# First weight loads on ScalarE's queue, a later place for the low-rank products, and products of constants ahead of the first projection

### What does this kernel compute?

```python
mod = (silu(c) @ wmod).reshape(8, 6, 1, 128)
sa, ca, ga, sb, cb, gb = (mod[:, k] for k in range(6))
h = layernorm(x) * (1 + ca) + sa            # x: 8 x 512 x 128
xz = einsum('btd,ed->bte', h, W_in)         # 256 outputs: xc and z
xc, z = split(xz, 2)
xconv = three_tap_convolution(xc, conv_w)   # along the tokens
xs = silu(xconv)
x_dbl = xs @ W_x.T                          # 64 low-rank, 16 B, 16 C
dt = softplus(x_dbl[..., :64] @ W_dt.T + b_dt) + 1e-5
A = exp(-exp(A_log) * dt[..., None]);  Bx = B * dt * xs
s_t = A_t * s_(t-1) + Bx_t                  # 16 states for each feature
y = (C @ W_C.T) * s.sum(-1) + D_param * xs
x = x + ga * (y @ W_out.T) * silu(z)        # then the feed-forward block
```

### Which lines change?

The loads of the square matrices and of the convolution rows move from the sync engine's queue to ScalarE's, behind those of `cols` and `wmod`. TensorE gets 14 products of a constant 128x128 matrix with itself ahead of the modulation products, and 6 more between the transposes of the first sequence and its projection; their result is never read. The low-rank products come behind the first projection instead of ahead of it. ScalarE's first modulation waits for the third of VectorE's modulation steps instead of for the last ones.

```diff
--- before.py
+++ after.py
@@ -53,6 +53,7 @@
 N_COLS = _at
 
 CHUNKS = T // 128
+FILL_BEFORE, FILL_AFTER = 14, 6
 
 X_LOADS = [(0, 1), (1, 2), (2, 4), (4, 6), (6, 8)]
 XN_BANKS = 3
@@ -248,8 +249,6 @@
             load_x(1)
             load(ident_sb[:], ident, ld_ident)
             load_x(2)
-            load(conv_rep[:], conv_rows.partition_broadcast(128), ld_conv)
-            load(wsq_sb[:], wsq, ld_wsq)
             load(wlow_sb[:], wlow, ld_wlow)
             load_x(3)
             load_x(4)
@@ -309,6 +308,11 @@
                     pe.wait_ge(zs_done, b - 1)
                 nc.tensor.matmul(bank[:, 6 + b % 2, :], w_z, seq(h1_all, b), start=True, stop=True).then_inc(z_mm, 1)
 
+            def occupy(n):
+
+                for _ in range(n):
+                    nc.tensor.matmul(bank[:, 7, 0:128], mean_mat[:], mean_mat[:], start=True, stop=True)
+
             def modulation_products():
                 pe.wait_ge(ld_wmod, 16)
                 pe.wait_ge(cond_done, 1)
@@ -334,11 +338,14 @@
                 pe.wait_ge(b_copied, 1)
                 nc.tensor.matmul(prep, m_dt[:], seq(xs_all, 0), start=True, stop=True).then_inc(dt_mm, 1)
 
+            pe.wait_ge(cen_set, 1)
+            occupy(FILL_BEFORE)
             modulation_products()
             pe.wait_ge(ld_ident, 16)
             transposes(0)
+            occupy(FILL_AFTER)
+            project_x(0)
             low_rank()
-            project_x(0)
             transposes(1)
             project_z(0)
             project_x(1)
@@ -503,6 +510,8 @@
         def _(act):
             act.dma_start(cols_sb[:], cols).then_inc(ld_cols, 16)
             act.dma_start(wmod_sb[:], wmod).then_inc(ld_wmod, 16)
+            act.dma_start(wsq_sb[:], wsq).then_inc(ld_wsq, 16)
+            act.dma_start(conv_rep[:], conv_rows.partition_broadcast(128)).then_inc(ld_conv, 16)
             act.wait_ge(ld_cols, 16)
             nc.scalar.activation(c_silu[:], col("c", 0, BATCH), ACT.Silu).then_inc(cond_done, 1)
 
@@ -588,7 +597,8 @@
                 act.wait_ge(a_exp_done, 1)
                 nc.scalar.activation(a_neg[:], a_pos[:], ACT.Copy, scale=-1.0).then_inc(a_ready, 1)
 
-            act.wait_ge(mod_done, 2)
+
+            act.wait_ge(mod_step, 3)
             modulate(0)
             silu_x(0)
             modulate(1)
```

### What did one profiled run look like?

How to read it: one execution, slowest core, us unless ns; L and a number is a source line. 1 busy time by engine, 2 the same in 40 slices (tenths; PEclk the granted TensorE clock), 3 DMA queues, 4 the chain that set the end, 5 groups by cost and what they waited for, 6 DMA issues and landing times.

```text
span 324.5 us, 2678 instructions
## 1 busy us (share of the span) xinstructions
PE 276.0 (85%) x624; PEld 112.5 (35%) x624; DVE 250.6 (77%) x339; ACT 215.7 (66%) x342; POOL 226.6 (70%) x129
## 2 busy tenths in 40 slices
PE   3799963252679998998999899999989998998995
PEld 3435310010124433443443344344334433443442
DVE  4677489986799899989989998999899899532000
ACT  1037999856379769958875975787587668434432
POOL 1425703999399989998998999899899978800000
PEclk9999977555679999999999999999999999999999
DMA  8966800972317423651652273345325000000000
GB/s 217 347 275 194 328 2 19 326 252 65 130 66 264 136 107 111 210 190 65 213 187 86 99 258 133 128 158 219 109 98 195 1 0 32 1 0 2 32 0 32
DMA packets 16048, 42.88 MB, mean 132 GB/s; under 512 B 1632, under 2 KB 6112, under 8 KB 15904
## 3 DMA queue, kind: packets, MB, share of 16 engines
q1 hardware_dynamic: 15744, 42.29, 38.5%
q10 hardware_dynamic: 288, 0.42, 0.4%
HBM read 40.34 MB, written 2.36 MB: 132 GB/s over the span
## 4 chain that ended last, share of the span: by engine, by line
PE 50%; DVE 19%; ACT 16%; issue 7%; POOL 3%; DMA 2%; SPq 1%; DVEq 0%; ACTq 0%; POOLq 0%
PE bank L436 15%; PE bank L448 14%; DVE s_ring L859 11%; DVE bu_ring L843 6%; ACT bank L571 4%; PE bank L403 3%; PE bank L421 3%; PE bank L404 2%; PE bank L416 2%; PE bank L408 2%; DMA wlow_sb<-in_wlow 2%; PE bank L392 2%; ACT h L646 2%; POOL s_sum L978 2%; ACT bank L634 1%
## 5 line engine op out<-in xcount | busy, mean ns | idle before, releaser
L859 DVE TENSOR_TENSOR_SCAN s_ring<-bank,bu_ring 128x512 f32<-128x512 f32 x128 | 148.4, 1206 | 3.4 <-ACT bank L571 3.1
L965 POOL TENSOR_TENSOR s_acc<-s_acc,s_ring 128x1024 f32<-128x1024 f32 x40 | 94.2, 2356 | 12.2 <-DVE s_ring L859 10.8
L448 PE MATMUL bank<-g_ring,w_sb 128*128 128x512 f32 x192 | 98.7, 596 | 1.5 <-ACT g_ring L654 1.5
L571 ACT ACTIVATE bank<-dt_all,a_neg 128x512 f32<-128x512 f32 x128 | 86.0, 686 | 17.9 <-DVE s_ring L859 17.8
L436 PE MATMUL bank<-h,w_sb 128*128 128x512 f32 x192 | 97.1, 592 | 0.0
L654 ACT ACTIVATE g_ring<-bank,cols_sb 128x512 f32<-128x512 f32 x96 | 65.7, 684 | 44.2 <-PE bank L436 44.1
L945 POOL TENSOR_TENSOR bu_ring<-b_rep,u_two 128x1024 f32<-128x1024 f32 x24 | 56.4, 2351 | 0.1
L448 PEld LDWEIGHTS bank<-g_ring,w_sb 128*128 128x128 f32 x192 | 35.8, 190 | 50.0 <-issue 39.7
L436 PEld LDWEIGHTS bank<-h,w_sb 128*128 128x128 f32 x192 | 36.5, 190 | 45.9 <-issue 44.2
L843 DVE TENSOR_TENSOR bu_ring<-b_rep,bank 128x1024 f32<-128x1024 f32 x40 | 47.5, 1205 | 0.0
L965 POOL TENSOR_TENSOR s_acc<-s_ring 128x1024 f32<-128x1024 f32 x8 | 18.8, 2352 | 17.1 <-DVE s_ring L859 17.1
(11 more groups left out here) (101 smaller groups left out, 263.6 us busy)
## 6 DMA issues: line engine op xcount, KB each, us to landing
b_rep<-b_dram SPq DMA_DIRECT2D x64, 512.0 KB, 4.5
x_res<-in_xT SPq DMA_DIRECT2D x1, 2048.0 KB, 12.4
outT<-out_sb SPq DMA_DIRECT2D x8, 256.0 KB, 2.1
s_ring<-in_x SPq DMA_DIRECT2D x3, 512.0 KB, 7.7
w_sb<-in_w SPq DMA_DIRECT2D x2, 768.0 KB, 11.3
s_ring<-in_x SPq DMA_DIRECT2D x2, 256.0 KB, 4.0
wmod_sb<-in_wmod ACTq DMA_DIRECT2D x1, 384.0 KB, 3.9
b_dram<-b_sb SPq DMA_DIRECT2D x8, 32.0 KB, 1.7
```

Source lines behind the costliest of these rows:

```text
L448: nc.tensor.matmul(net_out, w2_sb[:, e, m], g_ring[:, n % G_RING], start=False, stop=(t == TILES - 1)).then_inc(net_mm, 1)
L571: nc.scalar.activation(bank[:, q % A_RING, :], dt_all[:, i], ACT.Exp, scale=a_neg[:, n:n + 1]).then_inc(decay_done, 1)
L859: nc.vector.tensor_tensor_scan(s_ring[:, group % S_RING, n % PAIR], bank[:, q % A_RING, :], bu_ring[:, group % BU_RING, n % PAIR], 0.0, AL ...
L965: nc.gpsimd.tensor_tensor(s_acc[:], first, s_ring[:, (GROUPS * i + g) % S_RING], ALU.add).then_inc(added, 1)
```

### What were the times without the change?

| | before |
|---|---|
| median of 3 runs | 326.35 us (325.9 to 327.22) |
| profiled execution, its own time | 326.33 us |
| profiled execution, span of the core | 324.5 us |
| TensorE matmul busy | 276.0 us (85%) |
| VectorE busy | 250.6 us (77%) |
| ScalarE busy | 215.7 us (66%) |
| GpSimd busy | 226.6 us (70%) |

### What did the forecast say?

The prediction took TensorE's order to bound the first 18 us and VectorE to limit downstream. The projection's 4.1 us, less some small returning waits, was booked as 3.7 us, giving 322.6 us, range 321.2 to 325.6.

### Faster or slower?

Faster: a run takes 0.79% less time than it did.

The changed kernel takes 324.15 us (median of 20 runs, 322.54 to 327.3) against 326.5 us (median of 20, 325.47 to 329.74). The ratio is 0.9921, with a 95% interval of 0.99 to 0.9943, so 1.9 to 3.3 us were saved.

What follows compares the result with a forecast made beforehand.

Steps and rivals of the forecast that it cites:

- The same product takes half nine microseconds later, so the engine ran at the low level: First projection before the change: products of 2.00, 1.70 and 1.70 us against 0.86 later, read as 1.2 GHz until about 17.5 us.
- 14 products from 1.0 to 7.0 us, modulation products pushed back, partly returned: Start of TensorE's work: 14 added products at 0.43 us each delay the modulation products almost 2 us; a faster clock returns part.
- Projection over at 13.6 instead of 17.7, 4.1 us: First projection on TensorE: no wait for low-rank weights ahead, products 2.6 instead of 5.4 us, so it ends 4.1 us earlier.
- VectorE's last normalising hardly moves, but there is 4.3 us of slack: Downstream of the projection: last normalising stays near 29.26 to 32.17 us; TensorE's seventh transposes, at 35.09, can come about 4.3 earlier.
- ScalarE and the scans shift along: After the seventh transposes: ScalarE, dense from there, and the scans should start earlier along with TensorE.
- 3.7 us in all, 322.6 us: Whole kernel: 3.7 us booked as saved, time 322.6 us, with a chance of 0.78 for faster.
- the term of the prologue: The first 18 us, where TensorE's order sets the pace: the saving there was booked at 3.7 us.
- small waits: Some small waits were expected to return, so 3.7 us was booked instead of the projection's 4.1.

### Why was the prediction right?

The main cause of the measured gain, 326.5 to 324.15 us, is that TensorE runs its first projection at the 2.4 GHz level instead of 1.2. A 512-wide product there takes 0.86 instead of 1.70 us, the projection takes 2.8 instead of 5.4 us and ends at 13.3 instead of 17.7 us, and the first scan starts 3.3 us earlier. With the constant products taken out and all else as changed, the kernel took 326.73 us against 326.97 of before (ratio 0.9996, 0.9959 to 1.0034). With them alone in the kernel before it took 324.73 us against 326.97 (ratio 0.9948, 0.9925 to 0.9971). The whole change gives 0.9921 (0.99 to 0.9943). At the first scan, in one profile each, taking the products out cost 1.9 of the 3.3 us, and the products alone brought 2.6; both profiles hold other delays of 0.7 us or more, so they say that the clock is the largest of the parts that were measured, not how large. The Trainium skill, in "TensorE: Matmul & The Clock Gate", section "What's actually happening", says that the default state is the throttled one and that activity releases it. The traces agree: products of the same shape halve in time after some microseconds of work.

Point by point:

- **"The same product takes half nine microseconds later, so the engine ran at the low level": right.** The halving moved to the front with the constant products.
- **"14 products from 1.0 to 7.0 us, modulation products pushed back, partly returned": right.** They ran from 1.11 to 7.27 us, and the modulation products ended at 8.5 instead of 7.9 us. That delay cost little, since VectorE, busy before with other work, copied their result at 8.89 instead of 8.72 us. The transposes were done at 9.05 instead of the forecast 9.7, and the six further products at 10.4 instead of 11.0.
- **"Projection over at 13.6 instead of 17.7, 4.1 us": slightly small.** It was over at 13.27, 4.4 us earlier. Of the parts beside the clock, the loads measured 0.8 us at the first scan: with them put back, taps and projection came later and the scan started at 44.91 instead of 44.14 us. By the rows of the changed kernel the later place of the low-rank products was needed too: their weights landed at 12.3 us (issued at 2.80, 9.5 us on the way) instead of 11.03, and ahead of the projection they would have held it until then, where it started at 10.46.
- **"VectorE's last normalising hardly moves, but there is 4.3 us of slack": it just sufficed, and two costs at the second transposes had no term of their own.** The forecast set TensorE's seventh transposes, 35.09 us, against 30.3 us for their data, which is 4.8 us and not 4.3; by half of the last normalising (eight equal steps, an estimate) the data was there at 30.8, so 4.3 is right. The last normalising came 0.9 us later and the transposes 3.3 us earlier, at 31.75 us, so some 0.1 us was left. ScalarE took their result only at 34.25 us, so this is not yet the limit. The loss was at the second transposes. They had followed the projection at once and now began 1.1 us behind it. Some 0.6 us of that are the low-rank products, which now stand between the two. The other 0.4 us is a wait: VectorE makes the third statistics ahead of the second normalising, and the x data for them landed at 11.6 us, where before the statistics could start at 10.1. The two moved loads, 400 KB, had stood behind this one in the sync engine's queue and now run beside it: landing took 10.0 us from issue (median of the three large x loads) instead of 7.7, and 7.7 again with the two loads put back. The Trainium skill, in "DMA: Bandwidth & Descriptors", section "Issuing engines are not separate DMA queues", says that transfers from any issuing engine run on the same 16 engines and interleave. The trace agrees, by these landing times. With the normalising placed ahead of the statistics, the second transposes no longer waited for VectorE.
- **"ScalarE and the scans shift along": right.** From the end of the second transposes to the first scan it is 29.1 to 29.2 us in all eight profiles, whatever came before.
- **"3.7 us in all, 322.6 us": the term of the prologue was 3.3 us by the profiles, and the medians moved by 2.4.** The profiled execution was 322.99 us; the median, 324.15, lies in the range given. The 4.4 us at the projection less 0.6 for the low-rank products and 0.4 for the wait make the 3.3, nearly; for these losses the forecast had booked 0.4 us, as "small waits", and they came to 1.1.

The median moved less than the first scan, and the cause of that is open. From the first scan to the end of the span the eight profiles have 277.0 to 277.2 us four times, 278.1 to 278.2 three times and 279.6 once. It is no property of one edit in any way that I can see, and it goes with the granted clock between 80 and 100 us. Windows of the changed kernel (rest 277.1), at 5 us:

```profile
80.00:85.00 5.00, 3.42 (x5) 0.75 (x4) 3.52 (x5) 1.25 (x2) 2.34 (x1) 0.80 0.24 96
85.00:90.00 5.00, 3.66 (x9) 0.69 (x8) 5.00 (x7) 3.29 (x6) 3.79 (x2) 0.66 0.29 104
90.00:95.00 5.00, 3.87 (x9) 1.69 (x10) 4.97 (x6) 4.24 (x8) 5.00 (x4) 1.00 0.01 2
```

The kernel with the normalising moved (rest 278.1) stays at the low level to 90 us:

```profile
80.00:85.00 5.00, 3.42 (x4) 0.85 (x4) 3.33 (x4) 1.15 (x2) 2.34 (x1) 0.50 0.14 57
85.00:90.00 5.00, 4.31 (x10) 0.69 (x8) 4.57 (x5) 2.26 (x4) 3.71 (x2) 0.50 0.28 105
90.00:95.00 5.00, 3.55 (x9) 1.17 (x7) 4.70 (x5) 4.46 (x8) 4.16 (x3) 0.93 0.00 2
```

The kernel with the loads put back (rest 279.6) rises early and falls once more:

```profile
85.00:90.00 5.00, 3.12 (x10) 0.63 (x10) 5.00 (x5) 3.29 (x6) 2.85 (x2) 1.00 0.15 57
90.00:95.00 5.00, 3.08 (x4) 1.40 (x5) 4.23 (x6) 2.82 (x5) 4.32 (x3) 0.58 0.14 52
95.00:100.00 5.00, 5.00 (x9) 2.02 (x9) 4.96 (x5) 3.24 (x6) 5.00 (x3) 0.73 0.57 202
```

The granted clock is the third column from the end. That its return causes the steps of 1.0 and 2.5 us is read from these rows alone; no run isolated it. Whether the change makes a late return more likely, and so cost itself a part of its 3.3 us, is open; the interval of the ratio, 1.9 to 3.3 us, leaves room for it. The times of all executions give no clear sign of it. Over the executions that the ratios compare, the mean granted clock averages 0.932 for the changed kernel (20) and 0.934 for the one before (27), and among executions of equal mean clock, at the four commonest levels from 0.926 to 0.942, the median span is 1.7 to 3.6 us shorter after the change.

The shares of the low-rank order and of ScalarE's earlier wait were not taken apart by a run. In the changed kernel VectorE's last modulation step ended at 11.20 us, and ScalarE's first modulation began at 9.41; with the old wait it would, by these rows, have begun some 1.8 us later, and the projection with it. With both, but the loads in their old place, the first scan started at 44.91 us, the same as with the constant products alone; since the x data landed 0.8 us later in the latter profile and a VectorE step took 0.65 us longer, this bounds them loosely.

### What carries over to other kernels?

Where the first large products of a kernel take twice what the same products take later, keep TensorE working on constants up to them: here that took a 5.4 us projection to 2.8, and six small products in the hole just ahead of it did nearly as well as twenty (first scan at 44.6 against 44.1 us, one execution each). Before moving a load forward, look for the load that it will now share the engines with, and whether an in-order engine has work for that one ahead of what the path needs. For an effect under 1% with a spread of 1.3 to 1.5%, a time stamp at the end of the changed stage tells more than the medians.

### What was not expected of the hardware?

The granted clock is shown as 1.00 from the start of the span, also where products run at half speed (12 to 16 us of the kernel before), while a later slow stretch of the same kernel, 54 to 84 us, is shown as 0.50. The column does not show the level at the start of an execution.

The moment at which products become fast varies between executions. The same 14 constant products from 1.11 us on took 6.16 us in the changed kernel, all at the slow 0.44 us each, and 5.00, 5.47, 5.50 and 5.42 in four others, where the last ones must have been fast. With the constant products taken out of the changed kernel, the third product of the first projection, at 14.68 us, was fast, while in the kernel before all three were slow until 17.7 us. The Trainium skill, in "TensorE: Matmul & The Clock Gate", section "What's actually happening", calls that moment run-variable; these five agree.

A small VectorE operation takes 0.85 to 0.98 us instead of about 0.2 while GpSimd makes the taps. In the kernel with the normalising moved, where they were made at 8.27 us:

```profile
8.34 0.96 DVE L763 TENSOR_SCALAR a_mean<-a_mean 128x4 f32<-128x4 f32 x1
```

It ended with GpSimd's instruction (8.27 to 9.27 us); in the kernel with the loads back it took 0.17 us. It pushed the copy of the modulation result from 8.89 to 9.48 us, and this ate 0.3 of the 0.4 us expected there. In the changed kernel the same happened to another TENSOR_SCALAR, at 9.36 us for 0.98 us, where nothing on the path stood behind it. The Trainium skill, in "GPSIMD Engine Reference", section "1. Specifications", says that the two share their interfaces to the on-chip memory and contend for some VectorE instructions. Six of the eight profiles show such a stall, of 0.85 to 0.98 us, each beside the making of the taps; in the other two VectorE was at statistics then, which kept their pace. GpSimd's small operation on 128x4 elements, 1.01 us long, did not do this: beside it, at 10.86 us of the changed kernel, a VectorE TENSOR_SCALAR took its usual 0.23 us. No run isolated it.
